# Soft mixture of experts: the next eighth's logits in two halves of its slots, and the slot copies on another engine

**Trace summary.** The page is one execution under the profiler, slowest core; times in us unless marked ns, Lnnn a source line. Parts: engine busy times, 40 slices in busy tenths (PEclk is TensorE's granted clock), DMA queues, the critical chain, the costliest instruction groups (busy, mean ns, idle before and its releaser), DMA issues. The chain is left out here.

```text
span 8149.9 us, 166818 instructions
## 1 busy us (share of the span) xinstructions
PE 6748.2 (83%) x67266; PEld 4385.1 (54%) x67266; DVE 5223.7 (64%) x9523; ACT 3678.6 (45%) x5957; POOL 1673.9 (21%) x1711
## 2 busy tenths in 40 slices
PE   6747669888878999989987999994788488877998
PEld 4526436666654666655554666662344255544766
DVE  4543378888837777742226777773788566657677
ACT  3422336666554666652223666664221244442222
POOL 2200011111121222210002222220444222211222
PEclk6757669899988999999987999996999688888999
DMA  4520011011014444430013444440000277740000
GB/s 139 162 57 0 16 27 22 20 29 28 21 29 104 109 107 102 104 92 5 0 26 86 110 106 103 105 102 12 0 1 1 56 146 146 141 94 9 7 7 12
DMA packets 597801, 496.98 MB, mean 61 GB/s; under 512 B 260894, under 2 KB 491094, under 8 KB 595318
## 3 DMA queue, kind: packets, MB, share of 16 engines
q1 hardware_dynamic: 588682, 482.32, 25.4%
q10 hardware_dynamic: 8400, 4.58, 0.2%
HBM read 420.96 MB, written 65.32 MB: 60 GB/s over the span
## 5 line engine op out<-in xcount | busy, mean ns | idle before, releaser
L3121 DVE TENSOR_REDUCE L_xattn_mx<-L_xattn_pm 128x1 f32<-128x386 f32 (+2 forms) x4096 | 2098.2, 571 | 662.1 <-PE L_xattn_pm L2985 659.5
L3091 ACT ACTIVATE L_xattn_E<-L_xattn_sc 128x800 f32<-128x800 f32 (+2 forms) x1664 | 1329.4, 837 | 885.2 <-PE L_xattn_sc L3028 694.1
L2985 PE MATMUL L_xattn_pm<-L_xattn_k,L_xattn_qb 128*128 128x386 bf16 (+2 forms) x4096 | 1231.9, 354 | 208.7 <-issue 130.9
L3028 PE MATMUL L_xattn_sc<-L_xattn_QS,L_xattn_KS 128*128 128x200 bf16 (+4 forms) x9728 | 1077.8, 241 | 47.2 <-ACT L_xattn_E L3091 46.0
L3028 PEld LDWEIGHTS L_xattn_sc<-L_xattn_QS,L_xattn_KS 128*128 128x128 bf16 (+2 forms) x9728 | 709.4, 101 | 419.0 <-issue 217.4
L3013 PE MATMUL L_xattn_po<-L_xattn_E,L_xattn_v 128*9 128x100 f32 (+4 forms) x32768 | 927.0, 254 | 0.4 <-ACT L_xattn_E L3091 0.3
L3013 PEld LDWEIGHTS L_xattn_po<-L_xattn_E,L_xattn_v 128*9 128x9 f32 (+4 forms) x32768 | 670.6, 93 | 224.8 <-issue 167.8
L2985 PEld LDWEIGHTS L_xattn_pm<-L_xattn_k,L_xattn_qb 128*128 128x128 bf16 (+1 forms) x4096 | 397.7, 105 | 570.4 <-DVE L_xattn_mx L3121 312.7
L3091 ACT ACTIVATE L_xattn_E<-L_xattn_sc,L_xattn_biasT 128x800 f32<-128x800 f32 (+1 forms) x384 | 353.8, 926 | 380.0 <-PE L_xattn_sc L3028 376.7
L2935 POOL COPY L_xattn_v<-L_xattn_kv 128x1408 f32<-128x1408 f32 x96 | 130.5, 1360 | 1900.6 <-PE L_xattn_po L3013 1900.4
L299 DVE TENSOR_TENSOR l1f_h<-l1f_sg,l1f_u 128x400 f32<-128x400 f32 x256 | 145.6, 571 | 392.1 <-PE l1f_u L274 351.8
(11 more groups left out here) (611 smaller groups left out, 12134.0 us busy)
## 6 DMA issues: line engine op xcount, KB each, us to landing
L_xattn_KS<-kparts SPq DMA_DIRECT2D x576, 361.0 KB
L_xattn_kv<-in_ctx_dram SPq DMA_DIRECT2D x96, 704.0 KB
kparts<-l0a_part SPq DMA_DIRECT2D x32, 1083.0 KB, 5.4
L_xattn_k<-kparts SPq DMA_DIRECT2D x96, 361.0 KB
l0a_kc<-in_ctx_dram SPq DMA_DIRECT2D x32, 704.0 KB
L_xattn_QS<-L_xattn_qparts SPq DMA_DIRECT2D x768, 12.5 KB
L_xattn_KS<-L_xattn_ownparts SPq DMA_DIRECT2D x384, 25.0 KB
l1a_kdram<-l1a_kd SPq DMA_DIRECT2D x64, 117.2 KB
```

Source lines behind the costliest of these rows:

```text
L2985: nc.tensor.matmul(pm[bank][0:r, 0:width], qb16[p][:, w * WQ:w * WQ + r], k16[p][:, 0 if own else w // (H // 2), cols], start=True, stop=T ...
L3028: ins = nc.tensor.matmul(sc[n % 2][0:r, at:at + GC], KS[p][:, g, first[j]:first[j] + r], QSw[p][:, g * GC:(g + 1) * GC], start=True, stop= ...
L3091: nc.scalar.activation(E[n % NE][0:r, :].rearrange("s (e w) -> s e w", e=2), src, ACT.Exp, bias=0.0 if own else biasT[0:r, j, bass.ds(b, 1 ...
L3121: nc.vector.reduce_max(mx[p][0:r, w, c:c + 1], pm[bank][0:r, 0:min(KW, KEYS - c * KW)], AX).then_inc(z["emptied"], 1)
```

**Old kernel.**

| what | value |
|---|---|
| time, median of 3 runs | 8149.32 us (8134.72 to 8157.13) |
| the profiled execution | 8152.1 us, its span 8149.9 us |
| TensorE, whole kernel | 6748.2 us busy (83%) |
| VectorE, whole kernel | 5223.7 us busy (64%) |
| ScalarE, whole kernel | 3678.6 us busy (45%) |
| slot copies, VectorE L3452 | 128 of 689 ns, 88.2 us busy |
| bias additions, VectorE L3491 | 128 of 681 ns, 87.1 us busy |
| logits, TensorE L3350 | 512 records of 256 columns, 123.5 us busy |
| logit copies, ScalarE L3399 | 128 of 597 ns, 76.5 us busy |

**Reference program.**

```python
def _L3_ffn_ref(x, phi, W, b):
    N, P = (64, 32)
    logits = jnp.einsum('bmd,dnp->bmnp', x, phi)
    dispatch = jax.nn.softmax(logits, axis=0)
    bsz, m, n, p = logits.shape
    combine = jax.nn.softmax(logits.reshape(bsz, m, n * p), axis=-1).reshape(bsz, m, n, p)
    slots = jnp.einsum('bmd,bmnp->bnpd', x, dispatch)
    y = jnp.einsum('bnpd,nde->bnpe', slots, W) + b[None, :, None, :]
    return jnp.einsum('bnpd,bmnp->bmd', y, combine)
# called as: x = _layernorm(x + _L3_ffn_ref(x, L3_ffn_phi, L3_ffn_W, L3_ffn_b), axis=-1)
```

**Patch.** The logits of the next eighth come in two halves of 128 slots (`HS`), one half behind the other. A unit is now four sequences (`UB`) by 128 slots, a chunk eight sequences (`CB`) by 128 slots, so that both hold as many elements as before. There are 8 units and 4 chunks to a half. Half 0 takes its units in steps 0 to 4 and its chunks in steps 5 to 8, half 1 in steps 5 to 9 and 10 to 13; no step has more than one chunk. Maxima and sums are kept four sequences wide (`M4`, `S4`) and merged twice at the end of each half, and each half has its own reciprocal. GpSimd waits for both halves before it starts an eighth. The copy of the slots out of bA goes from VectorE to ScalarE, where it is the first thing in each step.

```diff
         NP = B // 2
         NS = NQ * NP
-        UN = [3, 2, 2, 3, 2, 2, 2] + [0] * (NP - 7)
-        CN = [0] * 7 + [1, 1, 2, 1, 1, 2] + [0] * (NP - 13)
-        NCH = sum(CN)
-        CB = B // NCH
+
+        HS, UB, CB = QS // 2, 4, 8
+        UH, CH_ = B // UB, B // CB
+        UN = [2, 2, 1, 2, 1, 2, 1, 2, 1, 2] + [0] * (NP - 10)
+        CN = [0] * 5 + [1, 1, 1, 1, 0, 1, 1, 1, 1] + [0] * (NP - 14)
         U0, C0 = [sum(UN[:j]) for j in range(NP + 1)], [sum(CN[:j]) for j in range(NP + 1)]
-        assert U0[NP] == NP and CB * NCH == B and CB == 4
+        assert U0[NP] == 2 * UH and U0[5] == UH and C0[NP] == 2 * CH_
         acc = s.sb("acc", [L, B, D1])
         LG, W = [s.sb(f"LG{p}", [L, B, QS]) for p in range(2)], [s.sb(f"W{p}", [D, EQ, D]) for p in range(2)]
         Z = [s.sb(f"Z{p}", [L, QS]) for p in range(2)]
-        M2, M, S2 = s.sb("M2", [L, 2, QS]), s.sb("M", [L, QS]), s.sb("S2", [L, 2, QS])
+        M4, M, S4 = s.sb("M4", [L, UB, HS]), s.sb("M", [L, HS]), s.sb("S4", [L, UB, HS])
         dn, st = [s.sb(f"dn{p}", [L, 2, QS]) for p in range(2)], [s.sb(f"st{p}", [D, 2, QS]) for p in range(2)]
         y1, Cs = [s.sb(f"y1{p}", [128, 2, SUB, D1]) for p in range(2)], [s.sb(f"Cs{p}", [128, SUB, 2 * L]) for p in range(3)]
         rec, mean, var, scr = s.sb("rec", [L, B]), s.sb("mean", [L, B]), s.sb("var", [L, B]), s.sb("scr", [L, D])
...
         LASTQ = NS - NP
         FB = 8
         flat = lambda ap: ap.rearrange("t b s -> t (b s)")
+        four = lambda ap: ap.rearrange("t (b s) -> t b s", s=HS)
+
+        def part(q, h, n, width):
+            return LG[q % 2][:, n * width:(n + 1) * width, h * HS:(h + 1) * HS]
         def units(t):
             q, j = t // NP + 1, t % NP
-            return [(q, q * NP + u, u) for u in range(U0[j], U0[j + 1])] if q < NQ else []
+            return [(q, q * 2 * UH + u, u // UH, u % UH) for u in range(U0[j], U0[j + 1])] if q < NQ else []
         def chunks(t):
             q, j = t // NP + 1, t % NP
-            return [(q, q * NCH + c, c) for c in range(C0[j], C0[j + 1])] if q < NQ else []
+            return [(q, q * 2 * CH_ + c, c // CH_, c % CH_) for c in range(C0[j], C0[j + 1])] if q < NQ else []
         @block.sync
         def _(sp):
...
                                            start=False, stop=True, skip_group_check=True)
                 ins.then_inc(clogged, 1)
-            def logits(q, U, u):
+            def logits(q, U, h, u):
                 if U >= 2:
                     pe.wait_ge(kept, U - 1)
-                for b in range(2):
-                    ins = nc.tensor.matmul(bL[U % 2][0:L, b * QS:(b + 1) * QS], xT[:, (2 * u + b) * L:(2 * u + b + 1) * L],
-                                           phi[:, q * QS:(q + 1) * QS], start=True, stop=True)
+                for b in range(UB):
+                    ins = nc.tensor.matmul(bL[U % 2][0:L, b * HS:(b + 1) * HS], xT[:, (UB * u + b) * L:(UB * u + b + 1) * L],
+                                           phi[:, q * QS + h * HS:q * QS + (h + 1) * HS], start=True, stop=True)
                 ins.then_inc(logited, 1)
             def experts(n):
...
                 if has(t):
                     slots(t)
                     combine(t)
-                for q, U, u in units(t):
-                    logits(q, U, u)
+                for u in units(t):
+                    logits(*u)
                 if has(t - 1):
                     experts(t - 1)
                 if has(t - 2):
...
         def _(act):
             nc.scalar.preload_act_table_set("natural_log_exp_and_others")
-            def keep_(q, U, u):
+            def slots_out(n):
+                act.wait_ge(slotted, n + 1)
+                if n >= 2:
+                    act.wait_ge(yed, n - 1)
+                nc.scalar.activation(st[n % 2][:].rearrange("d b s -> d (b s)"), bA[:], ACT.Copy).then_inc(slotsT, 1)
+
+            def keep_(q, U, h, u):
                 act.wait_ge(logited, U + 1)
                 if q >= 2 and u == 0:
                     act.wait_ge(dispatched, NP * (q - 1))
-                nc.scalar.activation(flat(LG[q % 2][:, 2 * u:2 * u + 2, :]), bL[U % 2][0:L, :], ACT.Copy).then_inc(kept, 1)
-
-            def exp_(q, G, c):
+                nc.scalar.activation(part(q, h, u, UB), four(bL[U % 2][0:L, :]), ACT.Copy).then_inc(kept, 1)
+
+            def exp_(q, G, h, c):
                 act.wait_ge(subbed, G + 1)
-                piece = flat(LG[q % 2][:, CB * c:CB * (c + 1), :])
+                piece = part(q, h, c, CB)
                 nc.scalar.activation(piece, piece, ACT.Exp).then_inc(exped, 1)
             def cexp(n):
...
             for t in STEPS:
                 if has(t):
+                    slots_out(t)
                     cexp(t)
-                for q, U, u in units(t):
-                    keep_(q, U, u)
-                for q, G, c in chunks(t):
-                    exp_(q, G, c)
+                for u in units(t):
+                    keep_(*u)
+                for c in chunks(t):
+                    exp_(*c)
                 if t - 3 >= LASTQ:
                     squares(t - 3)
             squares(NS - 1)
...
                 sums[0] += 1
                 ins.then_inc(summed, 1)
-            def slots_out(n):
-                dve.wait_ge(slotted, n + 1)
-                if n >= 2:
-                    dve.wait_ge(yed, n - 1)
-                nc.vector.tensor_copy(st[n % 2][:].rearrange("d b s -> d (b s)"), bA[:]).then_inc(slotsT, 1)
-
-            def maximum(q, U, u):
+            def maximum(q, U, h, u):
                 dve.wait_ge(kept, U + 1)
                 if u == 0:
                     return
-                pair = lambda n: LG[q % 2][:, 2 * n:2 * n + 2, :]
                 dve.wait_ge(maxed, at[0])
-                link(nc.vector.tensor_tensor(flat(M2[:]), flat(pair(0) if u == 1 else M2[:]), flat(pair(u)), ALU.max))
-                if u == NP - 1:
+                link(nc.vector.tensor_tensor(M4[:], part(q, h, 0, UB) if u == 1 else M4[:], part(q, h, u, UB), ALU.max))
+                if u == UH - 1:
                     dve.wait_ge(maxed, at[0])
-                    link(nc.vector.tensor_tensor(M[:], M2[:, 0, :], M2[:, 1, :], ALU.max))
-
-            def subtract(q, G, c):
+                    link(nc.vector.tensor_tensor(M4[:, 0:2], M4[:, 0:2], M4[:, 2:4], ALU.max))
+                    dve.wait_ge(maxed, at[0])
+                    if q or h:
+                        dve.wait_ge(subbed, (2 * q + h) * CH_)
+                    link(nc.vector.tensor_tensor(M[:], M4[:, 0, :], M4[:, 1, :], ALU.max))
+
+            def subtract(q, G, h, c):
                 if c == 0:
                     dve.wait_ge(maxed, at[0])
-                piece = LG[q % 2][:, CB * c:CB * (c + 1), :]
-                nc.vector.tensor_tensor(piece, piece, M[:].unsqueeze(1).to_broadcast([L, CB, QS]), ALU.subtract).then_inc(subbed, 1)
-
-            def total(q, G, c):
+                piece = part(q, h, c, CB)
+                nc.vector.tensor_tensor(piece, piece, M[:].unsqueeze(1).to_broadcast([L, CB, HS]), ALU.subtract).then_inc(subbed, 1)
+
+            def total(q, G, h, c):
                 dve.wait_ge(exped, G + 1)
-                pair = lambda n: LG[q % 2][:, 2 * n:2 * n + 2, :]
                 for u in range(2 * c, 2 * c + 2):
                     if u:
                         dve.wait_ge(summed, sums[0])
-                        add_up(nc.vector.tensor_tensor(flat(S2[:]), flat(pair(0) if u == 1 else S2[:]), flat(pair(u)), ALU.add))
-                if c == NCH - 1:
+                        add_up(nc.vector.tensor_tensor(S4[:], part(q, h, 0, UB) if u == 1 else S4[:], part(q, h, u, UB), ALU.add))
+                if c == CH_ - 1:
+                    z = Z[q % 2][:, h * HS:(h + 1) * HS]
+                    dve.wait_ge(summed, sums[0])
+                    add_up(nc.vector.tensor_tensor(S4[:, 0:2], S4[:, 0:2], S4[:, 2:4], ALU.add))
                     dve.wait_ge(summed, sums[0])
                     if q >= 2:
                         dve.wait_ge(dispatched, NP * (q - 1))
-                    add_up(nc.vector.tensor_tensor(Z[q % 2][:], S2[:, 0, :], S2[:, 1, :], ALU.add))
+                    add_up(nc.vector.tensor_tensor(z, S4[:, 0, :], S4[:, 1, :], ALU.add))
                     dve.wait_ge(summed, sums[0])
-                    nc.vector.reciprocal(Z[q % 2][:], Z[q % 2][:]).then_inc(inverted, 1)
+                    nc.vector.reciprocal(z, z).then_inc(inverted, 1)
             def biased(n):
                 q = n // NP
...
             dve.wait_ge(ones, 1)
             for t in STEPS:
-                if has(t):
-                    slots_out(t)
                 for u in units(t):
                     maximum(*u)
                 for c in chunks(t):
```

More of the change, by code:

```diff
@@ L3318, in _ @@
                 if i == 0:
-                    pool.wait_ge(inverted, q + 1)
+                    pool.wait_ge(inverted, 2 * (q + 1))
                 if n >= 2:
```

**Predicted.** TensorE was taken to bound the main part of the last stage. Seven eighths save about 5 us of waits and 4 of clock each, 63; the last about 5 more; less 8 for logits: 60 us, or 8089 us, between 8062 and 8128.

**Effect.** New time over old: 0.9944, so faster.

The changed kernel takes 8104.84 us (median of 4 runs, 8100.93 to 8108.02), the kernel before 8153.23 us beside it (4 runs): ratio 0.9944, 95% interval 0.9932 to 0.9957. It is faster, by 48.4 us between the medians (0.6%), inside the range given but with a fifth less than the 60 us foretold. It entered the stage 6.4 us later, in code that the change leaves alone (first logits at 7390.64 us, before at 7384.22), so the stage itself is 50.4 us shorter.

A forecast was written before the change was run, and what follows sets the result against it.

The forecast's parts named there:

- The main cause: In two-chunk steps of the last stage, expert products wait for VectorE's bias addition, 47.0 us over 26 waits, clock halved behind.
- the merges and second reciprocals fall into slack: In VectorE's work on the next eighth's softmax, the merges and second reciprocals added by the halves were given no cost.
- The cost of halved logits: On TensorE, half-width logits need twice as many weight loads: 0.06 us for each of 128 units, about 8 us.
- The clock: On TensorE behind waits for the bias addition, the lower clock's loss goes: about 4 us saved in each of seven eighths.
- The last eighth: The stage's final eighth was put at about 5 us of further saving.
- VectorE's time for a chunk step: In a step without logits VectorE needs 4.3 us against TensorE's 4.1, in only two or three steps, with slack around them.
- The way in which it could have ended slower: ScalarE's copies queue behind exponentials; TensorE waits about 0.7 us in 112 steps, clock stays, logits cost 8 us: 8180 us.

**Why the prediction was right, and by how much it was off.**

**The main cause.** The stage takes the 2048 slots in eight eighths of 16 steps; in seven of them VectorE also prepares the next eighth's softmax, in chunks of subtractions and sums. TensorE bounds the stage, and in the kernel before its expert products stood still for VectorE's bias addition where VectorE had the subtractions of two chunks, or one step later their sums, ahead of it. Spreading the chunks is enough to remove these waits: with the kernel before changed in one line, to one chunk in each of eight steps, none was left in the eighths, and 20.2 us of waits at their borders stood in place of 46.2. The change measured here took 21.9 of 46.2 us of such waits out of the seven eighths with logits (46.2 to 24.3), and 23.2 of 34.7 us of slower running at the lower clock behind them (34.7 to 11.5): 45.1 of the 50.4 us that the stage got shorter. The other gain is 7.0 us in the last eighth, where TensorE had waited for the slot copy on VectorE ten times, 4.2 us in all, and no longer does. The clock has no part in it, as it was granted at 1.00 there; the other 2.8 us are that the next product starts later behind such a wait than the wait listed (steps with a listed wait of 0.19 us took 4.51 us for 4.08). So the forecast had the direction right, and the mechanism in the main: waits for the bias addition, and the lower clock behind them.

**Both parts of the change act on the same stalls.** The prediction added them up without asking which was needed. With the slot copies alone moved to ScalarE the kernel was at 0.9948 of the time before; with the logits in halves and one chunk per step, but the copies left on VectorE, at 0.9955; with both, at 0.9944. They do not add: by the profiles the stage got 45.0 us shorter with the one, 36.2 with the other and 50.4 with both, since both shorten the same queue ahead of the same bias additions. And of the halves it is the even spreading that counts: with the kernel before left as it is but for one whole-width chunk in each of eight steps, it was at 0.9958, and with the slot copies moved as well, at 0.9931. Logits in halves aren't needed for the gain, and they bring extra merges and a second reciprocal that have to be placed.

**The step that failed: "the merges and second reciprocals fall into slack".** The forecast took the extra merges and the second reciprocal of each eighth for work that nothing waits for, and reckoned that 5 of 5.6 us of waits would go, so 0.6 be left; 3.5 are left on average, 2.80 of them in step 10. In the step before that wait VectorE does two maxima and the merges of one half, and the sums, merges and reciprocal of the other, ahead of the bias addition. In the third eighth this queue begins at 7657.55 us, when the logit copies come in, and holds the bias addition back to 7663.86; the expert products that wait for it could have started at 7661.84. With only the first half's sums put behind the bias addition and the accumulation of the output, the kernel took 8069.96 us against 8160.26 before (78.8 of these 90.3 us by the profiles of the stage, the rest not from the edit), the waits fell from 24.3 to 5.5 us over seven eighths and the clock's share from 11.5 to 1.3. That one order is worth 29.0 us in the seven eighths (590.6 to 561.6), more than the 9.6 us that the forecast was off.

**The cost of halved logits was mis-sized: foretold 8 us, measured 0.01 us for each of 128 units of logits, about 1 in all.** I took the price from the output product, eight records of 129 columns in 0.97 us. Sixteen records of the new shape take 1.84 us from start to start, 0.92 for eight, against 0.91 for four of double width; a step with two units takes 5.83 us against 5.81. The Trainium skill, in "TensorE: Matmul & The Clock Gate", section "Step-by-step: what each phase is for", says that the next tile's weights are loaded while the present matmul runs; the trace agrees, at 128 float32 columns per record too, 115 ns from record to record.

**The clock was mis-sized a little.** Foretold were 4 us for each of seven eighths, 28 in all; it was 23.2. A wait of 2.80 us was left in each eighth, and in five of the seven the clock still fell behind it. When that wait went, the granted clock was 1.00 from the second eighth on.

**The last eighth gave 7.0 us where I put 5. The start was left out:** maxima and chunks of the two halves interleave there, VectorE waits for logit copies that queue behind exponentials, and it costs 2.2 us once. The profiles with logits in halves have 44.0 to 44.5 us from the first logits to the first slots, those without 41.3 to 41.8.

**VectorE's time for a chunk step was right, the number of such steps not.** The forecast put a step with a chunk and no logits at 4.3 us of VectorE's time, in two or three steps. There are four, steps 10 to 13; two of them took 4.5 us in the third eighth, where GpSimd's multiplications ran beside the sums, and TensorE still did not wait there.

**The way in which it could have ended slower did not occur.** ScalarE's copies never kept TensorE waiting: ScalarE itself waited 190.4 us for slots to copy, in 89 of 128 steps. The 8180 us put on that way do not come out of their own terms either: 60 us of gain less 28 of clock leave 32, against 78 of new waits and 8 more for the logits, which makes about 8204.

**The sum, corrected:** 21.9 of waits, 23.2 of clock, 7.0 in the last eighth, 0.6 at the end, less 2.2 at the start: 50.4 us with unrounded terms, where I had 35, 28, 5, less 8 for the logits: 60. That the sum came within 9.6 us is in part luck: 17.9 us too much for waits and clock stood against 8 taken off for logits that cost next to nothing.

**What to carry to other kernels.**

Where an engine off the critical path serves the critical one in program order, look at what stands ahead of the serving instruction in the fullest step, not at the engine's mean load: VectorE was 69% busy in the seven eighths before and 62% after, and TensorE still waited. Try the order first (serve, then do the work of the next round): moving the sums of one half was worth 29 us in these eighths. Then spread the work evenly, which was one line here; moving work to another engine helps the same stalls and so adds less than it brings alone. And count a wait at more than its length where the clock falls behind it: 34.7 us came on top of 46.2 here, and single waits of 1.69 us cost up to 3.2 us more.

**What the hardware showed that I had not expected.**

The loss of clock behind a wait does not follow the wait's length alone. The same wait of 2.80 us in step 10 was followed by a loss of 2.7 us in two eighths, of about 2 in three, and of 0.14 in two; one of 0.79 us cost 0.07 or less in six eighths of seven (0.88 in the first, which starts at the lower clock). With the slot copies moved, waits of 5.1 us per eighth in three pieces cost 0.19 or 1.7 to 2.0 by turns. With one whole-width chunk a step and the copies moved, the same wait of 1.69 us at the border of an eighth was followed by a loss of 3.2 us three times, of 1.6 three times, and of none once. And the waits of 0.2 to 1.3 us in the last eighth left the granted clock at 1.00 in the kernel before, while it fell twice among like waits in the kernel with one chunk a step. What decides between them is open.

A small merge on VectorE, usually 0.42 us, took 1.37 us in the step shown, from 7661.26 to 7662.63, while GpSimd's multiplication ran from 7660.77 for 1.58 us; a sum of 512 columns takes up to 1.78 us instead of 0.69, and never more than 0.69 where no multiplication of GpSimd ran beside it. The Trainium skill, in "SBUF — State Buffer", section "SBUF: two separate sides", says that these two engines share a port pair, which one of them holds for its whole instruction while the other is blocked, also where the VectorE instruction has two inputs in SBUF and GpSimd's reads SBUF, as both do here; the trace agrees, the merge ending 0.28 us after the multiplication. In one step this adds 0.95 us to a queue of 6.3.

The stage began anywhere between 7360.7 and 7392.0 us in the seven profiles, in code that is the same in all. A difference of 10 us in this kernel is therefore read from the stage's own start, not from the end of the span.
